# A fused embedding, pair-product and MLP kernel: four 12500-row tables move from gathers to one-hot products in three chunks of four

## The edit

Of the 21 gathered fields, four (with tables of 12500 rows) are looked up by one-hot products in chunks 1, 2 and 3. In chunk 0 all 21 are still gathered. GpSimd thus issues 21 gathers a tile in tiles 0 to 3 and 17 a tile in tiles 4 to 15: 288 in place of 336.

- The four tables (3.2 MB) are loaded to SBUF and split in two float16 parts, by four ScalarE copies and four VectorE operations of 1600 elements a partition, after the look-ups of chunk 0 and before slot 0.
- Each chunk from 1 on has two more groups of two tables with 25 slices each: 86 slices for 36. A new slice is one compare of 1024 elements a partition, and 8 matmuls of 128 columns; an old one is a compare of 2048 and 16 matmuls of 64 columns. A product now yields four rows, and two bits of the id pick one.
- The ring of one-hot slices has 4 places for 6, and that of broadcast ids 3 for 4. The look-ups are spread evenly over the eight steps of each slot.
- Loops over chunks with register offsets are written out; the credits that were added to semaphores at the start are gone.

```diff
+MED_SIZE = 12500
+NM = 4
+MED = [f for f in range(NF) if ROWS[f] == MED_SIZE][:NM]
+REST = [f for f in range(NF) if f not in SMALL and f not in MED]
+BIG = MED + REST
+KM = MED_SIZE // TP
+PR = 2
+PRM = 4
+MGRP = 2
-RING = 6
+TABLES = [range(q * GRP, min(NS, (q + 1) * GRP)) for q in range(NG)] + \
+         [range(q * MGRP, (q + 1) * MGRP) for q in range(NGM)]
+SLICES = [KS[q * GRP] // PR for q in range(NG)] + [KM // PRM] * NGM
+RING = 4
+IDS_BUFS = 3
+PICK_LAG = 6
...
-IDS_BUFS = 4
...
+MORE = slices_in(1)
+SLOT_AT = [-(-MORE * t // TPC) for t in range(TPC + 1)]
+EARLY = 14
+MIDDLE = 18
...
+def slices_at(t, g):
+
+    lo, hi = SLOT_AT[t], SLOT_AT[t + 1]
+    ends = [0, 2, 5, 8, 11, 14, 17, 20, hi - lo]
+    return range(lo + ends[g], lo + ends[g + 1])
...
+def fields_gathered(T):
+
+    return range(0 if T < TPC else NM, NB)
...
+        parts_med = sb("parts_med", [128, NM, KM * 2 * DIM], F16)
...
 # SyncE
+            for m in (0, 2):
+                sp.dma_start(med_f32[m], med[:, MED_HOME[m], :]).then_inc(med_in[m], 16)
...
+            sp.wait_ge(ids_saved, 32)
+            sp.wait_ge(parts_ready, PLOADS)
+            for m in (1, 3):
+                sp.dma_start(med_f32[m], med[:, MED_HOME[m], :]).then_inc(med_in[m], 16)
...
 # GpSimd
-                for f in range(NB):
-                    pace(t, f)
+                for f in fields_gathered(T):
+                    pace(T, f)
                     pool.indirect_dma_start(
...
 # VectorE
+                nc.vector.tensor_scalar(onehot[0:TP, s % RING, 0:cnt, :], ids_bc[0:TP, o % IDS_BUFS, 0:cnt, :],
+                                        row, None, ALU.is_equal).then_inc(onehot_ready, 1)
...
+            def slot(T):
+                n = T // TPC + 1
+                mine = range(SLOT_AT[T % TPC], SLOT_AT[T % TPC + 1])
+                for s in mine[:EARLY]:
+                    compare_and_pick(n, s)
+                split_rows(T)
+                turn(T)
+                for s in mine[EARLY:MIDDLE]:
+                    compare_and_pick(n, s)
+                if T >= 2:
+                    split_products(T - 2)
+                for s in mine[MIDDLE:]:
+                    compare_and_pick(n, s)
...
+            for i in range(NM):
+                med_low(i)
+            for T in range((NCH - 1) * TPC):
+                slot(T)
...
 # TensorE, look_up
+                for i, j in enumerate(TABLES[q]):
+                    if q < NG:
+                        width = PR * WORDS
+                        ...
+                    else:
+                        width = PRM * WORDS
+                        half, side = i, 0
+                        moving = med_parts(j)[0:TP, PRM * k:PRM * (k + 1), :, :]
                     for t in range(TPC):
...
 # TensorE, slot
+                for g in range(GROUP_POS):
+                    if T >= 1 and g % 2 == 0:
+                        dots(T - 1, g // 2)
+                    if T >= 3:
+                        mlp(T - 3, g)
+                    if T < (NCH - 1) * TPC:
+                        for s in slices_at(T % TPC, g):
+                            if s == SOFF[NG] and T < TPC:
+                                pe.wait_ge(med_lo, NM)
+                            look_up(T // TPC + 1, s)
```

More of the change, by code:

```diff
@@ L67 @@
 KMAX = max(KS)
-GRP = 4
+KM = MED_SIZE // TP
+PR = 2
+PRM = 4
+MGRP = 2
 NG = -(-NS // GRP)
[L70 to L73, removed]
-RING = 6
-assert NSL % RING == 0 and all(KS[j] == PR * SLICES[j // GRP] for j in range(NS))
+NGM = NM // MGRP
+TABLES = [range(q * GRP, min(NS, (q + 1) * GRP)) for q in range(NG)] + \
+         [range(q * MGRP, (q + 1) * MGRP) for q in range(NGM)]
+SLICES = [KS[q * GRP] // PR for q in range(NG)] + [KM // PRM] * NGM
+SOFF = [sum(SLICES[:q]) for q in range(NG + NGM + 1)]
+RING = 4
+IDS_BUFS = 3
+PICK_LAG = 6
+assert all(KS[j] == PR * SLICES[j // GRP] for j in range(NS)) and len(MED) == NM
 WSCALE = 64.0
@@ L103, with groups_of, slices_in, slice_of @@
 PB = [sum(KS[:min(NS, i * GRP * NG // PLOADS)]) for i in range(PLOADS + 1)]
[L107 to L123, removed]
-IDS_BUFS = 4
+def groups_of(n):
+    return range(NG if n == 0 else NG + NGM)
+def slices_in(n):
+    return SOFF[len(groups_of(n))]
+FIRST_SLICE = [sum(slices_in(m) for m in range(n)) for n in range(NCH + 1)]
+FIRST_GROUP = [sum(len(groups_of(m)) for m in range(n)) for n in range(NCH + 1)]
+ORDER = [(n, q) for n in range(NCH) for q in groups_of(n)]
+MORE = slices_in(1)
+SLOT_AT = [-(-MORE * t // TPC) for t in range(TPC + 1)]
+GROUP_POS = 8
+EARLY = 14
+MIDDLE = 18
+def slice_of(s):
+    q = next(q for q in range(NG + NGM) if s < SOFF[q + 1])
+    return q, s - SOFF[q]
+def slices_at(t, g):
+    lo, hi = SLOT_AT[t], SLOT_AT[t + 1]
+    ends = [0, 2, 5, 8, 11, 14, 17, 20, hi - lo]
+    return range(lo + ends[g], lo + ends[g + 1])
+def end_of(o):
+    n, q = ORDER[o]
+    return FIRST_SLICE[n] + SOFF[q + 1]
+def half_slot_of_end(o):
+    n, q = ORDER[o]
+    if n == 0:
+        return 0
+    at = SOFF[q + 1] - 1
+    t = next(t for t in range(TPC) if at < SLOT_AT[t + 1])
+    late = 2 * (at - SLOT_AT[t]) >= SLOT_AT[t + 1] - SLOT_AT[t]
+    return 2 * ((n - 1) * TPC + t) + late
+LOADS_FIRST = FIRST_GROUP[1] + IDS_BUFS
+LOADS_AT = [[o for o in range(LOADS_FIRST, len(ORDER)) if half_slot_of_end(o - IDS_BUFS) == h]
+            for h in range(2 * NTILES)]
 IDS_COLS = NCH * NS * CHUNK // 128
-MOVES = ((0, 1), (2, 3), (4, 5), (6, 7), (), (), (), ())
+IDSM_ROWS = (NCH - 1) * NM
+IDSM_COLS = IDSM_ROWS * CHUNK // 128
+MOVES = ((0, 1), (2, 3), (4, 5), (6, 7), (8, 9), (), (), ())
 PIECE_INC = 16 * TWO * len(PIECES)
-GATHER_INC = 16 * NB
 FEED = 5
@@ L141, with rows_gathered, build @@
 PACE = 3
[L142 to L155, removed]
+def fields_gathered(T):
+    return range(0 if T < TPC else NM, NB)
+def rows_gathered(T):
+    return 16 * (NB + (T // TPC) * NR)
+def build(nc, small, med, big, ids_small, ids_med, ids_sample, ids_big, dense, w1, b1, w2, b2, w3, y):
     ctx = ExitStack()
@@ L210, in build @@
         small_in = [sem(f"small_in{i}") for i in range(PLOADS)]
+        med_in = [sem(f"med_in{i}") for i in range(NM)]
         pairs_made = sem("pairs_made")
@@ L291, in pack @@
                 for a in sides:
                     for piece in PIECES:
[L293 to L307, removed]
+                        out, src = piece_of(piece, T, a)
@@ L340, in _ @@
[L340 to L344, removed]
+            for o in range(IDS_BUFS, FIRST_GROUP[1]):
+                load_ids_bc(o)
+            sp.wait_ge(ids_cast, 2)
+            sp.dma_start(ids16m_dram.rearrange("r s -> (r s)").rearrange("(p n) -> p n", p=128), idm16).then_inc(ids_saved, 16)
+            for m in (0, 2):
+                sp.dma_start(med_f32[m], med[:, MED_HOME[m], :]).then_inc(med_in[m], 16)
@@ new lines, in _ @@
+            for o in range(FIRST_GROUP[1], LOADS_FIRST):
+                load_ids_bc(o)
+            sp.wait_ge(ids_saved, 32)
+            sp.wait_ge(parts_ready, PLOADS)
+            for m in (1, 3):
+                sp.dma_start(med_f32[m], med[:, MED_HOME[m], :]).then_inc(med_in[m], 16)
+            for T in range(NTILES):
+                if T % TPC == 0 and T // TPC + 1 < NCH:
+                    load_sample_ids(T // TPC + 1)
+                for h in range(2):
+                    for o in LOADS_AT[2 * T + h]:
+                        load_ids_bc(o)
+                if T == 1:
+                    sp.wait_ge(w1_ready, 1)
+                if T >= 1:
+                    pack(T - 1)
@@ L357, in gathers @@
-            def gathers(t):
-                if t >= TPC:
-                    pool.wait_ge(emb_read, t + 1 - TPC)
-                for f in range(NB):
-                    pace(t, f)
+                        pool.wait_ge(onehot_used, i - AHEAD)
+                    return
+                for e in range(EVACS):
+                    if f == fields[e * len(fields) // EVACS] and EVACS * (T - LAG) + e > 0:
+                        pool.wait_ge(gram_done, EVACS * (T - LAG) + e)
+            def gathers(T):
+                if T >= TPC:
+                    pool.wait_ge(emb_read, T + 1 - TPC)
+                for f in fields_gathered(T):
+                    pace(T, f)
@@ L374, in _ @@
             pool.wait_ge(gidx_rest, 16)
-            for t in range(1, NTILES):
-                gathers(t)
+            for T in range(1, NTILES):
+                gathers(T)
         @block.vector
@@ L407, in pick, with bit @@
-                last.then_inc(picked, 1)
+                if q < NG:
+                    for h in range(-(-cnt // 2)):
+                        na = min(2, cnt - 2 * h)
+                        both = looked[:, q, h, :, 0:na, :, :].bitcast(U32)
+                        first = TABLES[q][0] + 2 * h
+                        mask = odd[:, :, first:first + na].unsqueeze(3)\
+                            .broadcast_to([128, TPC, na, WORDS // 2])
+                        last = nc.vector.copy_predicated(both[:, :, :, 0, :], mask, both[:, :, :, 1, :])
```

(184 more changed lines are left out.)

437 lines of the change are left out of this document (216 added, 221 removed).

## The computation

```python
# 50 tables: 15 of 1000 rows, 14 of 1250, 7 of 12500, 14 of 125000; each row has 16 float32
e = jnp.stack([tbl_0[ids[:, 0]], ..., tbl_49[ids[:, 49]]], axis=1)   # (2048, 50, 16)
gram = jnp.einsum('bid,bjd->bij', e, e)
z = gram[:, I, J]                                                      # 1225 pairs, i < j
h = jnp.concatenate([z, dense_ctx], axis=1)                            # (2048, 1241)
h = jnp.maximum(h @ W_top1 + b_top1, 0.0)                              # 1241 x 512
h = jnp.maximum(h @ W_top2 + b_top2, 0.0)                              # 512 x 256
y = h @ W_top3                                                         # 256 x 1
```

## Where the time went without the edit

| | before |
|---|---|
| time, median of 3 | 505.71 us |
| profiled execution: its time, its span | 507.72 us, 505.9 us |
| GpSimd (POOL) busy | 348.9 us, 69% |
| TensorE (PE) busy | 342.5 us, 68% |
| VectorE (DVE) busy | 213.5 us, 42% |
| ScalarE (ACT) busy | 163.0 us, 32% |
| mean granted TensorE clock | 0.787 |

### One profiled run, no edit

One profiled execution on the slowest core, in us unless ns is written; L12 is line 12 of the kernel. 1 busy time (PEld: TensorE's weight loads), 2 busy tenths in 40 slices (PEclk: granted clock), 3 DMA queues, 4 the chain that ended last, 5 costly groups with the idle time before them and its releaser, 6 DMA issues.

```text
span 505.9 us, 18809 instructions
## 1 busy us (share of the span) xinstructions
PE 342.5 (68%) x8592; PEld 320.4 (63%) x8592; DVE 213.5 (42%) x351; ACT 163.0 (32%) x293; POOL 348.9 (69%) x342
## 2 busy tenths in 40 slices
PE   1576456286788779694977858584877656465667
PEld 1575356285677778594877758583866556465657
DVE  3697996351619172533437181615040311213110
ACT  2347222314442323313541503233431314031321
POOL 5787887777777777777777777777777777770000
PEclk9677767588769869786788979697769596958699
DMA  7964232323332413132232331211212122211200
GB/s 221 410 215 118 67 90 59 84 45 91 63 99 39 117 35 88 35 93 58 44 95 62 94 61 23 55 16 34 37 27 44 32 40 34 39 32 34 49 10 1
DMA packets 63135, 36.55 MB, mean 72 GB/s; under 512 B 52160, under 2 KB 58704, under 8 KB 62928
## 3 DMA queue, kind: packets, MB, share of 16 engines
q1 hardware_dynamic: 50580, 32.06, 20.9%
q0 software_dynamic: 10752, 2.77, 6.3%
q10 hardware_dynamic: 1724, 0.52, 0.4%
HBM read 24.26 MB, written 0.13 MB: 48 GB/s over the span
## 4 chain that ended last, share of the span: by engine, by line
POOL 45%; issue 18%; PE 13%; SPq 11%; ACT 5%; DMA 4%; DVE 4%; ACTq 2%; DVEq 0%; POOLq 0%
POOL emb L363 45%; SPq L294 11%; PE mlp_ps L574 7%; PE gram_ps L564 4%; ACT gram L663 3%; DMA emb<-tbl,gidx 2%; DMA z_both<-gram 2%; DVE z_both L426 2%; ACTq L800 1%; PE mlp_ps L597 1%; DVE turned L466 1%; ACT z_both L703 1%; DMA gidx<-ids_big 1%; DVE split L443 0%; ACT h L713 0%
## 5 line engine op out<-in xcount | busy, mean ns | idle before, releaser
L363 POOL DMA_INDIRECT emb<-tbl,gidx x336 | 348.5, 1037 | 104.9 <-issue 100.0
L574 PE MATMUL mlp_ps<-z_both,w_sb 127*128 127x128 f16 x2112 | 154.5, 244 | 8.5 <-DVE z_both L426 8.1
L574 PEld LDWEIGHTS mlp_ps<-z_both,w_sb 127*128 127x128 f16 x2112 | 146.4, 111 | 12.5 <-DVE z_both L426 10.3
L564 PE MATMUL gram_ps<-turned 32*64 32x50 f16 x4096 | 57.5, 210 | 104.9 <-ACT gram L663 68.8
L564 PEld LDWEIGHTS gram_ps<-turned 32*64 32x64 f16 x4096 | 45.7, 118 | 116.2 <-ACT gram L663 72.6
L388 DVE TENSOR_SCALAR onehot<-ids_bc,rows 125x2048 f16<-125x2048 f16 (+1 forms) x144 | 93.8, 699 | 38.3 <-PE look_ps L541 35.0
L541 PE MATMUL look_ps<-parts,onehot 125*128 125x64 f16 x1836 | 77.9, 207 | 37.4 <-DVE onehot L388 24.9
L541 PEld LDWEIGHTS look_ps<-parts,onehot 125*128 125x128 f16 x1836 | 72.5, 108 | 40.8 <-issue 17.0
L663 ACT ACTIVATE gram<-gram_ps 114x784 f32<-114x784 f32 x64 | 52.6, 822 | 51.8 <-PE gram_ps L564 51.8
L713 ACT ACTIVATE h<-mlp_ps,b_sb 128x128 f32<-128x128 f32 x64 | 19.9, 365 | 128.5 <-PE mlp_ps L574 116.5
L443 DVE TENSOR_SCALAR split<-emb 128x160 f16<-128x160 f32 (+1 forms) x32 | 6.9, 266 | 128.5 <-DMA emb<-tbl,gidx 128.5
(11 more groups left out here) (25 smaller groups left out, 70.9 us busy)
## 6 DMA issues: line engine op xcount, KB each, us to landing
ids_bc<-ids_dram SPq DMA_DIRECT2D x28, 512.0 KB
emb<-tbl,gidx POOLq DMA_INDIRECT x336
z_both<-gram SPq DMA_DIRECT2D x31, 121.0 KB
z_both<-w SPq DMA_DIRECT2D x1, 2816.0 KB
z_both<-gram SPq DMA_DIRECT2D x31, 90.8 KB
z_both<-gram SPq DMA_DIRECT2D x155, 6.2 KB
z_both<-gram SPq DMA_DIRECT2D x31, 60.5 KB
gram<-small SPq DMA_DIRECT2D x2, 512.0 KB, 4.9
```

Source lines behind the costliest of these rows:

```text
L363: pool.indirect_dma_start(emb[:, t % TPC, f, :], None, big[f], bass.IndirectOffsetOnAxis(ap=gidx[:, t, f:f + 1], axis=0)).then_inc(gathere ...
L564: last = nc.tensor.matmul(gram_ps[STEP * a:STEP * (a + 1), r, i * NF:(i + 1) * NF], turned[p, t % 2, b * NF:b * NF + STEP], buf[p, t % 2, ...
L574: return nc.tensor.matmul(mlp_ps[n // 2][:, n % 2, :], w1_sb[0:KP, k, w, n * 128:(n + 1) * 128], z_parts[0:KP, t % 2, x, k, :], start=(k = ...
```

## A guess before measuring

It took GpSimd to bound the kernel before, and VectorE in slots 0 to 2, then TensorE, after the change. Slot 3 near 128 us, nine 26 us slots ending at 362 us, and 130 us more gave 492 us, range 466 to 522.

## Timing with the edit

The kernel now needs 13.1% more time.

The changed kernel takes 573.64 us (median of 10 runs, 570.99 to 575.86), beside 507.77 us for the kernel before on the same chip. The ratio is 1.1306, with a 95% interval of 1.1272 to 1.1339. The profiled execution has a span of 567.5 us, where the one of before had 505.9 us. (One count ahead is to be corrected: of the 29 small tables 16 have 1000 rows and 13 have 1250.)

A forecast was written before the change was run, and what follows sets the result against it.

The forecast's parts named there:

- an even slower case of 530 us: Clock stays near 0.8, nine slots take 30 us each, last chunk 140 us; chance of slower 0.26.
- the size of the work on TensorE: 1200 added matmuls of 128 columns at 74 ns each: 7.4 us in each of twelve slots, 89 us in all.
- the pace of an undisturbed slot: From slot 3 on, TensorE's work of 29 us a slot comes down to 26 us with a faster clock.
- the direction of the clock: TensorE's clock, 0.67 to 0.84 before, rises to about 0.93 as TensorE has almost no idle time.
- a start of 128 us: Slots 0 to 2: 8 us of table splitting, three 22 us slots; slot 3 starts near 128 us, some 12 us later.
- nine slots of 26 us: From slot 3 on, nine slots at 26 us each, ending at 362 us.
- a last chunk of 130 us: Seven MLPs and five tiles of dots, some 115 us of TensorE, about 130 us with waits, where GpSimd needed 160.
- The engine: In slots 0 to 2 VectorE sets the pace, at 22 us a slot.
- the forecast's 1.30 us a gather: On GpSimd each gather costs 1.30 us, so 48 fewer take out 62 us; 17 gathers a tile need 22.1 us.

## Afterwards

### Why the prediction was wrong

The forecast was 492 us, with a range of 466 to 522 us, and an even slower case of 530 us was the strongest objection. The time is 573.6 us.

**The main cause.** The look-ups of the four tables by products are the loss. With the tables loaded and split but not looked up, and all 21 fields gathered, the kernel took 514.7 us (1.0136 times the one before). With the look-ups added and all 21 fields still gathered it took 578.0 us, 63 us more. Leaving out the 48 gathers then gave 4 us back: 573.6 us. Some 23 us of the loss come from one load: VectorE needs the sample ids (which row of a product to pick) at the start of chunks 2 and 3, and SyncE issues them only behind the 18 issues (14.8 us) that repack a tile, so that VectorE waited 11.3 and 11.7 us. With the id loads issued by ScalarE and the sample ids buffered twice the kernel took 550.2 us. Some 18 us come from the look-ups of chunk 1, which fall in the slots at the start: with products in chunks 2 and 3 alone it took 555.0 us. In the traces the first gain lies almost all between the rows of tiles 3 and 11 (20 us) and the second before the rows of tile 3 (21 us), so they are two different parts of the loss; the two edits were not tried together.

**What held: the size of the work on TensorE, the pace of an undisturbed slot, and the direction of the clock.** 1200 matmuls of 128 columns were forecast at 89 us and took 81.7 us. A slot was forecast at 26 us once the clock rises to 0.93 with fewer idle stretches; from tile 9 to 11 the rows came every 24.9 us, with a granted clock of 1.00 (the level of 2.4 GHz) and TensorE 0.90 busy. From 300 to 330 us, where TensorE first stood idle for 11.0 us and was busy for 0.47 of the stretch, the mean granted clock was 0.79; from 270 to 300 us, with TensorE 0.94 busy, it was 1.00. The Trainium skill, "TensorE: Matmul & The Clock Gate", section "Part 1: The HAM clock gate", says that "the default state is throttled, and activity releases the throttle"; the trace agrees by these two stretches.

**How far each term was off.** The forecast was a start of 128 us, nine slots of 26 us (234 us) and a last chunk of 130 us. By the first matmuls of the first layer in slots 3 and 12 the three were 143.7, 273.2 and 150.6 us: 16, 39 and 21 us more, which is the whole distance from 492 to the span of 567.5 us. In the kernel before they were 103.1, 250.2 and 152.6 us. The forecast took today's start as 116 us and today's last chunk as 160 us; with nine slots of 27.3 us these add up to 522 us and not to 505.9, so the base it reasoned from was wrong too.

**What failed first: one pace for all nine slots.** The prediction multiplied 26 us by nine. Eight slots, from the rows of tile 3 to those of tile 11, took 248 us, 31 us each. The two slots at the start of a chunk took 41 and 33 us. In the first of them VectorE waits for a 74 KB load (11.3 and 11.7 us), and TensorE then waits for VectorE. The prediction compared the busy times of three engines and never looked at SyncE, whose issues are not counted as busy. The 0.40 us load of the sample ids was issued 15.5 us after the first repacking issue ahead of it, at once when that batch was over; and the five loads of broadcast ids behind it, of which one takes 0.33 us where nothing holds it, occupied SyncE for 25.7 us, as each stands there until a compare is done. The Trainium skill, "DMA: Bandwidth & Descriptors", section "Anatomy of one DMA — SWDGE (gpsimd) path", says that DMA engines do not wait on semaphores and that any such wait happens on the issuing sequencer; these five loads agree. The same page, "Issuing engines are not separate DMA queues", says that issuing from several engines saves only the sequencer's time, which is usually small beside the transfer. Here it was not small: moving the id loads off that sequencer, and the sample ids a chunk ahead, was worth some 23 us. The wait alone does not cost this much: in the rearranged program without the four tables VectorE waited 11.3 us at the start of chunk 2 as well, and the kernel took 509.8 us. There VectorE waited for gathered rows right after it; the look-ups took that slack.

**Second: the start.** Slot 3 was put near 128 us, 12 us later than before. Its first MLP matmul came at 143.7 us and had come at 103.1 us, 40.6 us later. Without the four tables, in the rearranged program, it came at 107.3 us, and with the tables loaded and split and not used at 122.0 us: the loading and splitting is 15 us of the delay and the look-ups of chunk 1 the larger part, 22 us. The engine was named rightly (VectorE is 0.96 busy from 80 to 100 us, and TensorE 0.57), but a chunk's slices do not come in equal parts: the old wide ones come first, so slot 0 has 22 compares of 757 ns (their mean in this kernel), 16.7 us of them, and TensorE and VectorE wait for each other in between. The gathers of tiles 0 to 3 are all there as before, so nothing pays for it.

**Third: the last chunk.** It was to shrink from 160 to 130 us as it has fewer gathers. From slot 12 to the end it took 152.6 us before and 150.6 us after. SyncE begins to repack a tile there every 25.0 us before and every 24.7 us after. By the order of the programs the loop of ScalarE's copies, SyncE's 14.8 us of issues, the landing and ScalarE's next input sets that pace; this is argued, as no run changed that loop. How little the gathers were worth is shown by the kernel before with 17 in place of 21 in twelve tiles and nothing put in their place: 488.8 us, a gain of 19 us where the forecast's 1.30 us a gather makes 62 us. In this arrangement look-ups that cost nothing could not have given more.

**What stays open.** With the id loads off SyncE's queue the kernel still takes 8.4% longer than the one before, and a chunk's second slot still 33 us. In that slot (300 to 332 us of that run) TensorE waits five times, for 1.2 to 1.8 us, for ScalarE to empty the look-up banks, and once for 2.7 us for a compare behind the transposes; which of them matters was not tried.

### What to carry to other kernels

Before work is moved off the engine that bounds, take the work away without putting anything in its place and time that: it gives the ceiling of the whole change, here 19 us, against 82 us of added matmuls to be hidden. Look for the loop that comes next by the distance between equal events in a stretch where the bounding engine is idle or late, and count the queue that issues DMAs as an engine, as one 0.4 us load behind 15 us of issues stopped VectorE and, through it, TensorE for 11 us. When slots hold different work, price the worst one and the ones at the joints, not the mean.

### What the runs showed of the hardware that was not expected

- SyncE needs 0.82 us for each of the 18 repacking issues (14.74 us in all), and 0.32 to 0.44 us for a load of broadcast or sample ids in the slots when it need not wait, though a load of broadcast ids moves more data (up to 512 KB beside at most 121 KB). Why was not tried.
- With TensorE 0.89 to 0.94 busy the granted clock stayed at 1.00 for 60 us (240 to 300 us). With the added matmuls the old ones got cheaper: the first layer's 2112 took 140.0 us in place of 154.5 us. A busier TensorE is not slower by all of its added work: 1200 matmuls more raised its busy time by 44.7 us and not by 81.7 us.
- A gather's own time went from 1037 to 1087 ns, was 1057 ns in the rearranged program without the tables and 1082 ns with the look-ups and all 21 fields gathered. VectorE was busier in the kernels with look-ups (0.51 of the span for 0.42 and 0.43); that this is the cause was not shown.
